# The last stage of a two-layer attention and mixture-of-experts kernel: buffers in place and eight deep, and half of the final normalisation on GpSimd

**Profile.** One profiled execution on the slowest core, in us unless ns is written; L12 is line 12 of the kernel. 1 busy time (PEld: TensorE's weight loads), 2 busy tenths in 40 slices (PEclk: granted clock), 3 DMA queues, 4 the chain that ended last, 5 costly groups with the idle time before them and its releaser, 6 DMA issues. The chain is left out here.

```text
span 2267.1 us, 43092 instructions
## 1 busy us (share of the span) xinstructions
PE 1838.2 (81%) x11614; PEld 1239.9 (55%) x11615; DVE 1298.8 (57%) x3761; ACT 1115.8 (49%) x3629; POOL 978.4 (43%) x1371
## 2 busy tenths in 40 slices
PE   4665788888889598888889688788887888879991
PEld 2543455555544355555553366566665666658881
DVE  4775566666633366666643346555555555576675
ACT  3443466655652266556553255454454444544444
POOL 0001344444410244444440186666566665664432
PEclk8776899999999799999999899999999999999995
DMA  3004993000000000000000200000000000002213
GB/s 109 28 19 60 122 120 40 0 0 0 1 5 0 11 1 0 0 0 0 0 1 0 79 1 3 10 5 6 5 7 9 5 6 5 8 13 60 55 54 117
DMA packets 67469, 54.84 MB, mean 24 GB/s; under 512 B 6656, under 2 KB 61312, under 8 KB 66816
## 3 DMA queue, kind: packets, MB, share of 16 engines
q1 hardware_dynamic: 62976, 44.38, 12.0%
q0 software_dynamic: 4352, 8.95, 1.2%
HBM read 42.28 MB, written 28.48 MB: 31 GB/s over the span
## 5 line engine op out<-in xcount | busy, mean ns | idle before, releaser
L553 POOL TENSOR_TENSOR b_rot<-b_k_unit,b_tables 128x512 f32<-128x512 f32 x64 | 81.6, 1274 | 380.7 <-DVE b_k_unit L918 241.5
L632 PE MATMUL banks<-ident,b_rot 128*128 128x128 f32 x1024 | 148.8, 293 | 64.0 <-DVE b_rot L923 37.4
L808 ACT ACTIVATE b_prob<-banks,b_neg,b_q_scale 128x128 f32<-128x128 f32 x256 | 115.8, 452 | 120.8 <-DVE b_neg L954 120.8
L632 PEld LDWEIGHTS banks<-ident,b_rot 128*128 128x128 f32 x1024 | 118.1, 149 | 95.4 <-issue 55.0
L1670 DVE TENSOR_REDUCE c_neg<-banks 128x1 f32<-128x128 f32 x256 | 72.4, 283 | 168.6 <-PE banks L1401 153.7
L1314 POOL TENSOR_SCALAR c_prob<-c_prob,c_inv_sum 128x128 f32<-128x128 f32 x128 | 77.3, 604 | 168.4 <-DVE c_inv_sum L1676 168.3
L1553 ACT ACTIVATE c_prob<-banks,c_neg 128x128 f32<-128x128 f32 x128 | 46.8, 366 | 204.4 <-DVE c_neg L1671 204.4
L623 PE MATMUL banks<-b_wqkv,b_h 128*128 x256 | 125.7, 615 | 15.4 <-POOL b_h L548 8.6
L810 ACT ACTIVATE b_prob<-banks,b_neg,b_q_scale 128x192 f32<-128x192 f32 x256 | 128.8, 503 | 0.0
L1681 DVE COPY c_prob_t<-banks 128x384 f32<-128x384 f32 x128 | 71.2, 556 | 92.1 <-PE banks L1411 87.1
L799 ACT ACTIVATE b_prob_t<-banks 128x384 f32<-128x384 f32 x128 | 62.7, 490 | 120.5 <-PE banks L660 120.2
(11 more groups left out here) (354 smaller groups left out, 5374.5 us busy)
## 6 DMA issues: line engine op xcount, KB each, us to landing
expert_rows<-in_pad SPq DMA_DIRECT2D x8, 2064.0 KB, 47.2
d_x_row<-expert_rows SPq DMA_DIRECT2D x72, 64.5 KB, 1.9
d_w<-in_d_w SPq DMA_DIRECT2D x2, 2048.0 KB, 10.3
x_fea<-in_x_fea SPq DMA_DIRECT2D x16, 128.0 KB, 2.3
x_tok<-in_x SPq DMA_DIRECT2D x16, 128.0 KB, 2.3
out_x<-d_res SPq DMA_DIRECT2D x8, 256.0 KB, 2.3
b_wqkv<-in_b_wqkv SPq DMA_DIRECT2D x1, 1536.0 KB, 8.4
d_w<-in_c_w SPq DMA_DIRECT2D x1, 1536.0 KB, 11.8
```

Source lines behind the costliest of these rows:

```text
L553: nc.gpsimd.tensor_tensor(by_head(rot_k[j][:, 0, :]), by_head(k_unit[:, :]), table(l, 2, j), ALU.mult)
L632: last = mm(bank(b)[:, c * P:(c + 1) * P], src[:, w, c * P:(c + 1) * P], M.ident[:, :], is_transpose=True, start=(w == 0), stop=(w == 1))
L808: a(own_p[:, k, 0:P], bank(b)[:, 0:P], ACT.Exp, bias=own_n[:, k, 0:1], scale=q_scale[u][:, 0, 2 * p + k:2 * p + k + 1], accum_out=own_s[:, ...
```

**Starting point.**

| what | value |
|---|---|
| time, median of 3 runs (lowest to highest) | 2268.21 us (2266.06 to 2271.18) |
| the profiled execution's own time | 2268.99 us |
| its span in the profile | 2267.1 us |
| busy over the whole span | PE 1838.2, DVE 1298.8, ACT 1115.8, POOL 978.4 us |
| last `expert_answers` tile scattered, about | 2220 us |
| span of the last stage's arithmetic and stores, about | 2224 to 2267 us |
| busy in one block of that stage, 2244.29 to 2248.96 | DVE 2.44, ACT 3.21, POOL 1.26 us |
| stores `out_x<-d_res` | 8, 256 KB each, 2.3 us from issue to landing |

**Reference program.**

```python
x = _layernorm(x + _L1_attn_ref(x, ...), axis=-1)        # x: 16 x 256 x 128, f32
# _L1_ffn_ref(x, Wr, W1, W2): 8 experts, FFN 512, top 2, capacity 1280
probs = softmax(xf @ Wr)                                   # xf: 4096 x 128
topk_probs, topk_experts = top_k(probs, 2)
y = zeros_like(xf)
for e in range(8):
    mask = topk_experts == e
    gate = sum(where(mask, topk_probs, 0.0), axis=-1)
    vals, idx = top_k(where(any(mask), gate, -inf), cap)
    g = where(isfinite(vals), vals, 0.0)
    h = relu(xf[idx] @ W1[e]) @ W2[e]
    y = y.at[idx].add(g[:, None] * h)
x = _layernorm(x + y, axis=-1)                             # (x - mean) / sqrt(var + 1e-5)
return x
```

**Change tried.**

- The loaded blocks `back[b]` are now worked on in place: `first[b]` (the first answer) takes the place of `part` and `res`, `total[b]` is the second answer's own place. So nothing of the stage is shared between blocks, and the waits for `var`, `res_ready` and `stored` of two blocks before fall away. `st`, `mv`, `lnv`, `rstd` and `shifted` get one tile for each block.
- Four of the blocks lie in `M.d_w1`, the other four in tiles of their own.
- ScalarE scales two blocks ahead (one before).
- Of the four 128 x 128 normalisations of a block ScalarE does two; GpSimd does the other two with `tensor_scalar` (multiply by the column `rstd`, add the column `shifted`). A store waits for both.

```diff
--- before.py
+++ after.py
@@ -1841,20 +1841,21 @@
         x_hi, x_lo = ([sb(f"d_x_{part}{u}", [P, P], F32R) for u in range(2)] for part in ("hi", "lo"))
         hid, hid_t = ([sb(f"d_{what}{u}", [P, FFN]) for u in range(2)] for what in ("hid", "hid_t"))
         y = [sb(f"d_y{k}", [P, DIM]) for k in range(8)]
-        spent = [w[:, :, :].rearrange("p w c -> p (w c)").bitcast(F32) for w in (M.c_w_hi, M.c_w_lo)]
-        back = [spent[b // 3][:, b % 3 * 2 * BLK:(b % 3 + 1) * 2 * BLK].rearrange("p (k t c) -> p k t c", k=2, t=TB) for b in range(6)]
-        back = back + [sb(f"d_back{b}", [P, 2, TB, DIM]) for b in (6, 7)]
-        total, res, part = ([sb(f"d_{what}{u}", [P, TB, DIM]) for u in range(2)] for what in ("total", "res", "part"))
-        st, mv = [sb(f"d_st{u}", [P, TB, 6]) for u in range(2)], [sb(f"d_mv{u}", [P, TB, 2]) for u in range(2)]
-        lnv, rstd, shifted = ([sb(f"d_{what}{u}", [P, TB]) for u in range(2)] for what in ("lnv", "rstd", "shifted"))
+        spent = M.d_w1[:, :, :].rearrange("p e f -> p (e f)")
+        back = [spent[:, b * 2 * BLK:(b + 1) * 2 * BLK].rearrange("p (k t c) -> p k t c", k=2, t=TB) for b in range(NBLK // 2)]
+        back = back + [sb(f"d_back{b}", [P, 2, TB, DIM]) for b in range(NBLK // 2, NBLK)]
+        first, total = ([back[b][:, k, :, :] for b in range(NBLK)] for k in range(2))
+        st, mv = [sb(f"d_st{b}", [P, TB, 6]) for b in range(NBLK)], [sb(f"d_mv{b}", [P, TB, 2]) for b in range(NBLK)]
+        lnv, rstd, shifted = ([sb(f"d_{what}{b}", [P, TB]) for b in range(NBLK)] for what in ("lnv", "rstd", "shifted"))
+        ON_ACT = TB // 2
 
         names = ("ranked_14 ranked_15 chosen place_14 place_15 row_ready listed x_turned x_high x_split h_made h_ready h_turned ht_ready y_made y_ready "
-                 "own counted summed equal_ready ranked loop kept_ready scaled added own_t var rstd shift_ready res_ready own_ln spare").split()
+                 "own counted summed equal_ready ranked loop kept_ready scaled added own_t var rstd shift_ready res_act res_pool own_ln spare").split()
         S = {}
         for name in names:
             S[name] = sem("d_" + name)
         x_loaded, y_sent = [sem(f"d_x_loaded{k}") for k in range(8)], [sem(f"d_y_sent{k}") for k in range(8)]
-        came, stored = [sem(f"d_came{b}") for b in range(NBLK)], [sem(f"d_stored{u}") for u in range(2)]
+        came, stored = [sem(f"d_came{b}") for b in range(NBLK)], sem("d_stored")
         bank = M.bank
         block = ctx.enter_context(nc.Block())
         exists = lambda at, lag: at is None or at >= lag
@@ -1895,10 +1896,10 @@
             for b in range(NBLK):
                 sp.dma_start(back[b][:, :, :, :], answers[b, :, :, :, :]).then_inc(came[b], 16)
             for b in range(NBLK):
-                sp.wait_ge(S["res_ready"], b + 1)
-                sp.dma_start(out_v[b, :, :, :], res[b % 2][:, :, :]).then_inc(stored[b % 2], 16)
-            for u in range(2):
-                sp.wait_ge(stored[u], 16 * NBLK // 2)
+                sp.wait_ge(S["res_act"], b + 1)
+                sp.wait_ge(S["res_pool"], b + 1)
+                sp.dma_start(out_v[b, :, :, :], first[b]).then_inc(stored, 16)
+            sp.wait_ge(stored, 16 * NBLK)
 
         @block.tensor
         def _(pe):
@@ -2017,31 +2018,28 @@
 
             def scale(b):
                 act.wait_ge(came[b], 16)
-                if b > 1:
-                    act.wait_ge(S["var"], b - 1)
                 for t in range(TB):
-                    last = a(part[b % 2][:, t, :], back[b][:, 0, t, :], ACT.Copy, scale=kept[0][:, b * TB + t:b * TB + t + 1])
+                    last = a(first[b][:, t, :], first[b][:, t, :], ACT.Copy, scale=kept[0][:, b * TB + t:b * TB + t + 1])
                 last.then_inc(S["scaled"], 1)
 
             def root(b):
                 own.at(b)
                 act.wait_ge(S["var"], b + 1)
-                own.link(a(lnv[b % 2][:, :], mv[b % 2][:, :, 1], ACT.Ln, bias=M.eps[:, :]))
-                a(rstd[b % 2][:, :], lnv[b % 2][:, :], ACT.Exp, scale=-0.5).then_inc(S["rstd"], 1)
+                own.link(a(lnv[b][:, :], mv[b][:, :, 1], ACT.Ln, bias=M.eps[:, :]))
+                a(rstd[b][:, :], lnv[b][:, :], ACT.Exp, scale=-0.5).then_inc(S["rstd"], 1)
 
             def normalise(b):
                 act.wait_ge(S["shift_ready"], b + 1)
-                if b > 1:
-                    act.wait_ge(stored[b % 2], 16 * (b // 2))
-                for t in range(TB):
-                    last = a(res[b % 2][:, t, :], total[b % 2][:, t, :], ACT.Identity, bias=shifted[b % 2][:, t:t + 1], scale=rstd[b % 2][:, t:t + 1])
-                last.then_inc(S["res_ready"], 1)
+                for t in range(ON_ACT):
+                    last = a(first[b][:, t, :], total[b][:, t, :], ACT.Identity, bias=shifted[b][:, t:t + 1], scale=rstd[b][:, t:t + 1])
+                last.then_inc(S["res_act"], 1)
 
             act.wait_ge(S["kept_ready"], 1)
             scale(0)
+            scale(1)
             for b in range(NBLK):
-                if b + 1 < NBLK:
-                    scale(b + 1)
+                if b + 2 < NBLK:
+                    scale(b + 2)
                 root(b)
                 if b > 0:
                     normalise(b - 1)
@@ -2156,23 +2154,20 @@
 
             def shift(b):
                 dve.wait_ge(S["rstd"], b + 1)
-                v.scalar_tensor_tensor(shifted[b % 2][:, :], mv[b % 2][:, :, 0], -1.0, rstd[b % 2][:, :], ALU.mult, ALU.mult).then_inc(S["shift_ready"], 1)
+                v.scalar_tensor_tensor(shifted[b][:, :], mv[b][:, :, 0], -1.0, rstd[b][:, :], ALU.mult, ALU.mult).then_inc(S["shift_ready"], 1)
 
             for b in range(NBLK):
-                u = b % 2
                 own_t.at(b)
                 dve.wait_ge(S["added"], b + 1)
-                if b > 1:
-                    dve.wait_ge(S["res_ready"], b - 1)
                 for t in range(TB):
-                    place = own_t.done(v.scalar_tensor_tensor(total[u][:, t, :], back[b][:, 1, t, :], kept[1][:, b * TB + t:b * TB + t + 1],
-                                                              part[u][:, t, :], ALU.mult, ALU.add))
+                    place = own_t.done(v.scalar_tensor_tensor(total[b][:, t, :], total[b][:, t, :], kept[1][:, b * TB + t:b * TB + t + 1],
+                                                              first[b][:, t, :], ALU.mult, ALU.add))
                 own_t.wait(place)
                 for t in range(TB):
-                    place = own_t.done(v.bn_stats(st[u][:, t, :], total[u][:, t, :]))
+                    place = own_t.done(v.bn_stats(st[b][:, t, :], total[b][:, t, :]))
                 own_t.wait(place)
                 for t in range(TB):
-                    last = v.bn_aggr(mv[u][:, t, :], st[u][:, t, :])
+                    last = v.bn_aggr(mv[b][:, t, :], st[b][:, t, :])
                 last.then_inc(S["var"], 1)
                 if b > 0:
                     shift(b - 1)
@@ -2209,10 +2204,24 @@
             over_tiles(pool, tile, nothing)
             send(MOST - 2, 6)
             send(MOST - 1, 7)
+            def add(b):
+                pool.wait_ge(S["scaled"], b + 1)
+                both = first[b].rearrange("p t c -> p (t c)")
+                nc.gpsimd.tensor_tensor(both, both, M.xb[:, 1, b * BLK:(b + 1) * BLK], ALU.add).then_inc(S["added"], 1)
+
+            def normalise(b):
+                pool.wait_ge(S["shift_ready"], b + 1)
+                for t in range(ON_ACT, TB):
+                    last = nc.gpsimd.tensor_scalar(first[b][:, t, :], total[b][:, t, :], rstd[b][:, t:t + 1], shifted[b][:, t:t + 1], ALU.mult, ALU.add)
+                last.then_inc(S["res_pool"], 1)
+
+            add(0)
             for b in range(NBLK):
-                pool.wait_ge(S["scaled"], b + 1)
-                nc.gpsimd.tensor_tensor(part[b % 2][:, :, :].rearrange("p t c -> p (t c)"), part[b % 2][:, :, :].rearrange("p t c -> p (t c)"),
-                                        M.xb[:, 1, b * BLK:(b + 1) * BLK], ALU.add).then_inc(S["added"], 1)
+                if b + 1 < NBLK:
+                    add(b + 1)
+                if b > 0:
+                    normalise(b - 1)
+            normalise(NBLK - 1)
 
 
 class Memory:
```

**Outcome.** Run time stayed within half a per cent, down by 0.41%.

| | before | after |
|---|---|---|
| time, median of 7 runs (lowest to highest) | 2269.85 us (2266.06 to 2272.45) | 2259.54 us (2257.26 to 2263.62) |
| the profiled execution's own time | 2268.99 us | 2257.26 us |
| its span | 2267.1 us | 2255.4 us |
| first `total` starts | 2226.70 us | 2224.29 us |
| last `total` starts | 2258.30 us | 2244.18 us |

The ratio of the times is 0.9959, with a 95% interval of 0.9947 to 0.9971: about 9 us faster. So from here on the stage is measured from the start of its first `total` to the end of the span: 40.4 us before, 31.1 us after, 9.3 us less.

What follows compares the result with a forecast made beforehand. With the ring opened, the busiest engine was to set the last stage's pace, taken as 3.2 us per block. Steps saved 9.2 us and the tail 0.9, about -10 us: 2258 us, range 2252 to 2264.

Steps and rivals of the forecast that it cites:

- a ring of waits: Last stage: VectorE's total waits 2.16 us for ScalarE's result two blocks earlier; two buffers close this ring, eight open it.
- the steps between the blocks: Last stage, first to last total: seven steps of 3.2 us, 22.4 instead of 31.6 us, so 9.2 us saved.
- the tail behind the last total: End of last stage, 8.8 us before: eight ScalarE normalisations (3.3 us) become four beside four on GpSimd (2.4): 0.9 saved.
- The pace, forecast at 3.2 us per block: Last stage: 3.2 us per block instead of 4.67, taken between VectorE's 2.5 undisturbed and 3.4 with slowed totals.
- The scalings, forecast at 0.60 us each: GpSimd in the last stage: two 128x128 scalings per block, 0.60 us each by its attention rows; 2.5 us with its load.
- The rival named in the prediction: Last stage: GpSimd's two-column scalings take 1.8 us each or both engines slow: 4.9 us per block, about 2271; slower given 0.04.

**Why the prediction was right, and which terms of it were wrong.**

The kernel was forecast to fall from 2268 to 2258 us, and the median after is 2259.54 us. The direction held, and so did the main mechanism, a ring of waits that the depth opens. Two terms were off, in opposite directions: the steps between the blocks took 2.5 us less than forecast, and the tail behind the last total 3.3 us more. That they nearly cancelled, so that 9.3 us were saved of the 10.1 forecast, is luck. (Times of the stage run from the start of its first total to the end of the span.)

**The main cause: the depth opened a ring of waits.** With two buffers, VectorE's total of a block waited 2.16 us for ScalarE's normalisation of the block two earlier, and the blocks came every 4.67 us although the busiest engine, ScalarE, had 3.2 us of work in each. One turn of the ring is a total (1.14 us), its statistics (1.25), Ln and Exp (0.50), the normalisation behind them on ScalarE (1.63) and the hand-overs: 4.67 us. With eight of everything and the normalisations left on ScalarE, the stage from its first total to the end fell from 40.4 to 32.4 us (2261.48 us in all). With half of the normalisations on GpSimd and the buffers still two deep, it fell only to 38.2 us. Both together gave 31.1 us. So the depth is 8.0 of the 9.3 us if taken first, and 7.1 if taken last. ScalarE's order is a part of the ring, since it takes Ln and Exp of a block ahead of the normalisation of the block before; a kernel two deep with that order alone changed was not run, so whether this would have been enough is open.

**The pace, forecast at 3.2 us per block, is 2.60.** The seven steps from the first to the last total took 19.9 us, not 22.4 (before 31.6). The forecast chose 3.2 us between VectorE's 2.5 us undisturbed and 3.4 us with totals slowed by GpSimd, "since GpSimd will now nearly always run beside VectorE". It called this the middle, which would be 2.95. GpSimd does run beside VectorE: it is busy 2.48 of 2.60 us. But only its 128x512 add slows a total; beside its 128x128 scalings, four totals take 1.19 instead of 1.14 us, and in the steady state the adds fall beside the statistics, which keep their 0.87 us. VectorE, which never waits, then sets the pace, with GpSimd and ScalarE (2.43 us) close behind. The scalings, forecast at 0.60 us each by a one-column form of another stage, took 0.45 us with VectorE idle and about 0.63 beside the totals (1.25 us for two).

**Where an add does meet a total, the total waits it out.** In the kernel after, the adds of the next two blocks ran into the totals of the first block: the first took 1.25 and the fourth 1.40 us instead of 0.34, both ending just behind an add that was running. The four took 3.10 us, and the second block started 4.33 us after the first (3.30 before), a step for which the forecast had no term of its own. Holding each add until the totals ahead of it were done brought this to 1.14 and 2.52 us, and the stage from 31.1 to 29.3 us, with the loads running at the same 400 GB/s. The Trainium skill, "SBUF — State Buffer", section "Who interferes with whom", says that a VectorE instruction with two SBUF inputs contends with a GpSimd instruction that reads SBUF. For the adds the trace agrees (1.25 and 1.40 us for 0.34); for the scalings, which read SBUF too, the totals hardly changed (0.35 to 0.37 us each), and it was GpSimd that slowed, from 0.45 to about 0.63 us. The length of GpSimd's instruction does not explain the difference, as two other stages of the kernel before show. In local attention VectorE has an instruction of two 128x4 inputs that takes 0.16 us alone. Wherever it started with 0.67 us or more left of a 128x256 instruction of GpSimd with two inputs (0.72 us), it took 0.69 to 0.74 us and ended just behind it. In the causal attention stage an instruction of VectorE with two 128x16 inputs (0.17 us alone) started 14 times inside GpSimd's 128x256 scaling, which has one such input and is longer (0.92 us); it took 0.17 to 0.54 us and always ended first.

This also corrects what the share on GpSimd is worth. With the depth alone the seven steps took 23.6 us, and with the share 19.9. With the adds held behind the totals they took 19.1 and 18.1 us. So of the 3.7 us that the share took off the steps, 2.7 came from where it made the adds fall and 1.0 from ScalarE's smaller load. Against this stands the tail, 11.2 us with the share and 8.8 without. That is why, with the adds held, the depth alone took 27.9 us to the end, less than the full change with the same wait (29.3).

**The step that failed: the tail.** From the start of the last total to the end it was 8.8 us before. The forecast took 0.9 us off it, for four of ScalarE's last eight normalisations that run on GpSimd at the same time. The arithmetic of the tail did shrink, by 1.5 us (from 6.1 to 4.6), but the tail as a whole grew to 11.2 us, 2.4 more. What the forecast did not see was that the program ends when every engine's closing DRAIN has ended, and that GpSimd's (the instruction that closes its program in this stage) ended 6.6 us after its last working instruction. Before, GpSimd had finished at 2256.03 and this was hidden behind ScalarE and the store. The change gave GpSimd work up to 2248.57, and the DRAIN to 2255.18 stood alone behind the last store, which landed at 2251.26. Two runs show it as the cause. One useless 0.60 us instruction, put behind the last normalisation on GpSimd in the kernel before, made the stage 4.8 us longer while the last store kept its place. And one more DRAIN in the kernel after, put where GpSimd sat idle while the answers were loaded, brought the closing DRAIN from 6.6 to 0.08 us and the stage from 31.1 to 26.3 us (2256.45 us in all), about 3.7 us of it in the tail and the rest because block 0's totals then met one add instead of two.

**The rival named in the prediction did not come.** It was that the two-column scaling would take 1.8 us or that both engines would slow each other to 4.9 us per block; each scaling took 0.45 to 0.83 us, and the blocks came every 2.60 us. The price put on it (2271 us) counted the slower pace alone; by the forecast's own terms, four scalings of 1.8 us in the tail would have added some 4 us more.

What stays open: what the DRAIN waits for. In the two stages without indirect DMAs on GpSimd it ended 0.05 to 0.07 us after the last instruction, and in this one it took 6.6 us once; that the scatters are the reason fits all of this, but no kernel without them was run. It is not their landing: where the DRAIN was put early, the last scatter had landed at 2219.30, 5.3 us before that DRAIN ended.

**What to carry to other kernels.**

Before counting what a freed engine saves, look for the ring: an engine that idles in every block for the block two before may be held by buffers, not by work. An engine that did not matter at the end can come to set it when it is given the last piece; look in the page's exit instructions how long each engine's closing DRAIN takes, and leave that engine's last work early, or pay its DRAIN in an idle stretch. Where GpSimd adds two tensors, keep this away from VectorE's instructions with two inputs; where they fall in time can outweigh which engine has how much to do.

**What the runs showed of the hardware.**

- GpSimd's DRAIN in a stage with indirect DMAs ended 6.60 to 6.62 us after its last instruction in seven kernels, whatever that instruction was (a 128x512 add or a 128x128 scaling). It was paid once: after an early DRAIN of that length, the closing one ended 0.08 us after the last instruction. In the two stages without indirect DMAs it ended 0.05 to 0.07 us after the last instruction. In the causal attention stage, whose last GpSimd work is an indirect DMA, it ended 4.66 us behind it.
- A VectorE total of two 128x128 inputs, 0.34 us alone, took 1.25 to 1.41 us where it met a running 128x512 add of GpSimd, in the kernels before and after and in that with the depth alone. It took 0.35 to 0.37 us beside GpSimd's 128x128 scaling, which went from 0.45 to 0.58 and 0.69 us. VectorE's statistics, with one input, kept their 0.87 us beside the adds.
